# Cross-attention keys of eleven head pairs: from four-chunk products inside the pair loop to seven block products in a stage before it

### What does this kernel compute?

```python
x = _rmsnorm(hidden_states, ln_weight)
h_q = (x @ w_q.T).reshape(b, lq, H, DH)                  # H = 32, DH = 128
h_k = (key_value_states @ w_k.T).reshape(b, lk, H, DH)
h_v = (key_value_states @ w_v.T).reshape(b, lk, H, DH)
score = jnp.einsum('bqhd,bkhd->bhqk', h_q, h_k) + position_bias[None]
score = jnp.where(m, score, -jnp.inf)
score = jax.nn.softmax(score, axis=-1)
attn = jnp.einsum('bhqk,bkhd->bqhd', score, h_v).reshape(b, lq, H * DH)
out = attn @ w_out.T
```

### Which lines change?

The keys of pairs 0 to 4 are now the early ones, projected during layer 0 as before. Those of pairs 5 to 15 are projected in a new stage between layer 0 and the loop, each pair as seven block products of two chunks (42 matmuls), with weight sums and their cut on GpSimd and ScalarE and seven adds on VectorE; four sums of context blocks are made once during layer 0. The four key tiles of a pair go to HBM. The loop loads the keys of every pair from there and projects none. All queries take the seven-product form, so pair 0 differs from the others only in its missing output tiles, and pairs 1 to 15 share one body; the queries' second PSUM bank is 1 instead of 4. The input sums for the queries and the second half of the third normalisation and its transposes lie in the new stage. The order of the key weights in memory follows the blocks.

```diff
--- before.py
+++ after.py
...
-EARLY_LAST = EARLY_TILES - 2
+LATER = PAIRS - EARLY
...
+        cs_hi = [cut(R, 2048 * n, 2, HALF) for n in range(4)]
+        cs_lo = [cut(R, 2048 * n + 1024, 2, HALF) for n in range(4)]
+        km_hi = [R[:, 8192:9216], R[:, 12288:13312]]
+        km_lo = [R[:, 9216:10240], R[:, 13312:14336]]
+        kt_hi, kt_lo = R[:, 10240:11008], R[:, 11008:11776]
+        kp_raw = [RAW1[:, WK * BLK:(WK + 1) * BLK], kraw.rearrange("p a b -> p (a b)")]
+        kp_t = RAW1[:, WO * BLK:WO * BLK + 768]
+        kp_out = [F[:, n * HALF:(n + 1) * HALF] for n in range(4)]
+        kp_u = F[:, 2048:2560]
 
 
...
+            def later_weights(j):
+                if j >= 2:
+                    sp.wait_ge(km_ready, j - 1)
+                sp.dma_start(kp_raw[j % 2], weights[EARLY + j, :, WK * BLK:(WK + 1) * BLK]).then_inc(ld_kp[j % 2], 16)
+
+            def later_spill(j, u, added):
+                sp.wait_ge(kp_added, 7 * j + added)
+                sp.dma_start(kd[4 * (EARLY + j) + u], kp_out[u]).then_inc(kp_spilled[u], 16)
+
...
+            for j in range(LATER):
+                if j + 2 < LATER:
+                    later_weights(j + 2)
+                if j == LATER - 1:
+                    sp.wait_ge(kt_ready, LATER)
+                    first_block(WO)
+                    for u in range(2):
+                        sp.wait_ge(spilled[0], 8 * EARLY_TILES)
+                        sp.wait_ge(spilled[1], 8 * EARLY_TILES)
+                        sp.dma_start(kst[:, u, :], kd[u]).then_inc(ld_k[u], 16)
+                for u, added in ((0, 1), (1, 4), (3, 6), (2, 7)):
+                    later_spill(j, u, added)
+
...
+            def ctx_sum(n, a, b, op):
+                pool.tensor_tensor(cs_raw[:, n], a, b, op).then_inc(cs_in, 1)
+
+            def ctx_low(n, count):
+                pool.wait_ge(cs_hi_s, count)
+                pool.tensor_tensor(cs_lo[n], cs_raw[:, n], cs_hi[n].bitcast(F32), ALU.subtract).then_inc(cs_ready, 1)
+
+            C_11, C_12 = rawT[:, 0:2, 0:HALF], rawT[:, 2:4, 0:HALF]
+            C_21, C_22 = rawT[:, 0:2, HALF:T], rawT[:, 2:4, HALF:T]
+
             early_split(0)
             early_split(1)
             half_root(1, 0)
             early_split(2)
             half_root(1, 1)
             early_split(3)
+            for c in range(DC):
+                pool.wait_ge(ld_ctxT[c], 16)
+            ctx_sum(0, C_21, C_22, ALU.add)
+            ctx_sum(2, C_11, C_21, ALU.subtract)
+
...
+            def later_sums(j):
+                w11, w21, w22, w12 = (kp_raw[j % 2][:, n * 256:(n + 1) * 256] for n in range(4))
+                t3, t2, t4 = (kp_t[:, n * 256:(n + 1) * 256] for n in range(3))
+                t1 = w12
+                pool.wait_ge(ld_kp[j % 2], 16 * (j // 2) + 16)
+                if j > 0:
+                    pool.wait_ge(kt_ready, j)
+                pool.tensor_tensor(t3, w22, w12, ALU.subtract).then_inc(kp_t_s, 1)
+                pool.wait_ge(kp_t_s, j * 4 + 1)
+                pool.tensor_tensor(t1, w12, w11, ALU.subtract).then_inc(kp_t_s, 1)
+                pool.wait_ge(kp_t_s, j * 4 + 2)
+                pool.tensor_tensor(t2, w22, t1, ALU.subtract).then_inc(kp_t_s, 1)
+                pool.wait_ge(kp_t_s, j * 4 + 3)
+                pool.tensor_tensor(t4, w21, t2, ALU.subtract).then_inc(kp_t_s, 1)
+
+            def later_main_lo(j):
+                pool.wait_ge(km_hi_s, j + 1)
+                pool.tensor_tensor(km_lo[j % 2], kp_raw[j % 2], km_hi[j % 2].bitcast(F32), ALU.subtract
+                                   ).then_inc(km_ready, 1)
+
+            def later_t_lo(j):
+                pool.wait_ge(kt_hi_s, j + 1)
+                pool.tensor_tensor(kt_lo, kp_t, kt_hi.bitcast(F32), ALU.subtract).then_inc(kt_ready, 1)
+
...
+            later_sums(0)
+            later_main_lo(0)
+            later_t_lo(0)
+            later_sums(1)
+            third_root(0)
+            later_main_lo(1)
+            third_root(1)
+            for j in range(1, LATER):
+                later_t_lo(j)
+                if j + 1 < LATER:
+                    later_sums(j + 1)
+                    later_main_lo(j + 1)
+                if j == 3:
+                    v_lo(0)
+                if j == LATER - 3:
+                    pool.wait_ge(y_ready, B)
+                    weight_sums(0)
+            q_main_lo(0)
...
+            def later_main_high(j):
+                act.wait_ge(kp_t_s, 4 * j + 2)
+                if j >= 2:
+                    act.wait_ge(kp_done, 7 * (j - 2) + 4)
+                copy(km_hi[j % 2], kp_raw[j % 2]).then_inc(km_hi_s, 1)
+
+            def later_t_high(j):
+                act.wait_ge(kp_t_s, 4 * j + 4)
+                if j >= 1:
+                    act.wait_ge(kp_done, 7 * j)
+                copy(kt_hi, kp_t).then_inc(kt_hi_s, 1)
+
+            def later_first(j):
+                act.wait_ge(kp_done, 7 * j + 1)
+                if j > 0:
+                    act.wait_ge(kp_added, 7 * j)
+                copy(kp_u, PS[KP_BANKS[0]]).then_inc(kp_copied, 1)
+
+            def later_fifth(j):
+                act.wait_ge(kp_done, 7 * j + 3)
+                if j > 0:
+                    act.wait_ge(kp_spilled[3], 16 * j)
+                copy(kp_out[3], PS[KP_BANKS[2]]).then_inc(kp_copied, 1)
+
+            later_main_high(0)
+            later_t_high(0)
...
+            def later_add(j, n, o, a, b, needs):
+                if needs > 0:
+                    dve.wait_ge(kp_added, 7 * j + needs)
+                dve.tensor_tensor(o, a, b, ALU.add).then_inc(kp_added, 1)
+
+            def kp_ps(j, n):
+                dve.wait_ge(kp_done, 7 * j + n + 1)
+                return PS[KP_BANKS[n]]
+
+            def later_adds_1(j):
+                dve.wait_ge(kp_copied, 2 * j + 1)
+                if j > 0:
+                    dve.wait_ge(kp_spilled[0], 16 * j)
+                later_add(j, 1, kp_out[0], kp_ps(j, 1), kp_u, 0)
+                dve.wait_ge(kp_copied, 2 * j + 2)
+                if j > 0:
+                    dve.wait_ge(kp_spilled[1], 16 * j)
+                later_add(j, 2, kp_out[1], kp_ps(j, 3), kp_out[3], 0)
+
+            def later_adds_2(j):
+                later_add(j, 3, kp_u, kp_ps(j, 4), kp_u, 1)
+                later_add(j, 4, kp_out[1], kp_out[1], kp_u, 3)
+                later_add(j, 5, kp_u, kp_ps(j, 5), kp_u, 4)
+                later_add(j, 6, kp_out[3], kp_out[3], kp_u, 5)
+                if j > 0:
+                    dve.wait_ge(kp_spilled[2], 16 * j)
+                later_add(j, 7, kp_out[2], kp_ps(j, 6), kp_u, 5)
+
...
+            def s_low(n, count):
+                dve.wait_ge(s_hi_s, count)
+                dve.tensor_tensor(s_lo[n], s_raw[n], f(s_hi[n]), ALU.subtract).then_inc(s_ready, 1)
+
+            def s_op(n, a, b, op, done=False):
+                settle()
+                step(dve.tensor_tensor(s_raw[n], a, b, op))
+                if done:
                     settle()
-                    last = step(dve.tensor_tensor(o, o, term, op))
-                settle()
-                dve.sem_inc(s_in, 1)
-
-            def s_step(n):
-                if n > 0:
-                    s_low(n - 1)
-                    dve.wait_ge(s_ready, n)
-                if n == 0:
-                    chain(ra, f(X_21[0]), ALU.add, f(X_22[0]), (ALU.add, f(X_21[1])), (ALU.add, f(X_22[1])))
-                elif n == 1:
-                    chain(rb, f(X_11[0]), ALU.subtract, f(X_21[0]), (ALU.add, f(X_11[1])), (ALU.subtract, f(X_21[1])))
-                elif n == 2:
-                    chain(rb, ra, ALU.subtract, f(X_11[0]), (ALU.subtract, f(X_11[1])))
-                elif n == 3:
-                    chain(ra, f(X_12[0]), ALU.subtract, rb, (ALU.add, f(X_12[1])))
-
-            def pair(i, first=False, last=False, early=False, plain=False):
+                    dve.sem_inc(s_in, 1)
+
...
+            for j in range(LATER):
+                later_adds_1(j)
+                if j == 0:
+                    dve.wait_ge(xn_ready, 3 * B)
+                    for b in half(1):
+                        attention_residual(b)
+                later_adds_2(j)
+                if j == 0:
+                    settle()
+                    dve.wait_ge(rms_ready, 2)
+                    for b in half(1):
+                        attention_input(b)
+                if j == 1:
+                    for b in half(1):
+                        lo_T(grp(LN3_T, b), b, xT_hi, xT_lo)
+                if j == 2:
+                    for b in half(0):
+                        attention_residual(b)
+                    settle()
+                if j == 3:
+                    s_op(S_1, f(X_21[0]), f(X_22[0]), ALU.add)
+                    s_op(S_1, s_raw[S_1], f(X_21[1]), ALU.add)
+                if j == 4:
+                    s_op(S_1, s_raw[S_1], f(X_22[1]), ALU.add, done=True)
+                    s_op(S_2, s_raw[S_1], f(X_11[0]), ALU.subtract)
+                if j == 5:
```

(192 more changed lines are left out.)

353 lines of the change are left out of this document (135 added, 218 removed).

### Where does the old version spend its time?

How to read it: one execution, slowest core, us unless ns; L and a number is a source line. 1 busy time by engine, 2 the same in 40 slices (tenths; PEclk the granted TensorE clock), 3 DMA queues, 4 the chain that set the end, 5 groups by cost and what they waited for, 6 DMA issues and landing times.

```text
span 1124.0 us, 18409 instructions
## 1 busy us (share of the span) xinstructions
PE 1108.6 (99%) x6346; PEld 964.0 (86%) x6346; DVE 624.5 (56%) x1602; ACT 446.3 (40%) x1078; POOL 374.3 (33%) x268
## 2 busy tenths in 40 slices
PE   9999999999999999999999999999999998999998
PEld 7788888988999988888889898888888886888886
DVE  5745855866556644444443444434444467687675
ACT  4361354454344444343434343434444344222221
POOL 4250233443443442333335342424333221122121
PEclk9999999999999999999999999999999999999999
DMA  9350002032022210111102020101010021213312
GB/s 344 107 175 32 20 29 83 27 90 80 29 87 89 60 58 24 56 39 41 61 19 79 9 70 23 56 23 56 23 56 23 28 84 57 103 66 112 112 56 75
DMA packets 26574, 74.81 MB, mean 67 GB/s; under 512 B 3872, under 2 KB 5920, under 8 KB 26416
## 3 DMA queue, kind: packets, MB, share of 16 engines
q1 hardware_dynamic: 26336, 74.38, 20.1%
q10 hardware_dynamic: 208, 0.04, 0.0%
HBM read 67.07 MB, written 7.34 MB: 66 GB/s over the span
## 4 chain that ended last, share of the span: by engine, by line
PE 95%; DVE 2%; issue 1%; ACT 1%; DMA 1%; POOL 0%; DVEq 0%; POOLq 0%; ACTq 0%
PE psum L1348 26%; PE psum L1350 26%; PE psum L1349 26%; PE psum L1626 5%; PE psum L1525 5%; PE psum L1491 2%; PE psum L1365 1%; PE psum L1372 1%; PE psum L1470 1%; DMA k_early<-kst 1%; DVE X L1336 0%; DVE xT_lo L904 0%; PE psum L1424 0%; ACT XN L649 0%; PE psum L1425 0%
## 5 line engine op out<-in xcount | busy, mean ns | idle before, releaser
L537 POOL TENSOR_TENSOR R<-RAW,R 128x1024 fp32r<-128x1024 f32 (+1 forms) x70 | 141.8, 2042 | 303.6 <-ACT R L640 303.6
L1348 PE MATMUL psum<-R 128*128 128x512 f32 x404 | 163.0, 403 | 1.7 <-DVE R L904 1.4
L1350 PE MATMUL psum<-R 128*128 128x512 f32 x404 | 157.9, 391 | 0.0
L1349 PE MATMUL psum<-R 128*128 128x512 f32 x404 | 157.8, 391 | 0.0
L1192 DVE CUSTOM_DVE_ANT_0 RAW<-psum,RAW 128x128 f32<-128x128 f32 x256 | 59.2, 288 | 165.7 <-PE psum L1626 165.4
L1348 PE MATMUL psum<-R,cT 128*128 128x256 f32 x512 | 148.3, 290 | 0.0
L1350 PE MATMUL psum<-R,cT 128*128 128x256 f32 x512 | 144.7, 283 | 0.0
L1349 PE MATMUL psum<-R,cT 128*128 128x256 f32 x512 | 144.7, 283 | 0.0
L593 POOL TENSOR_TENSOR RAW<-RAW 128x512 f32<-128x512 f32 x64 | 82.8, 1295 | 172.1 <-DVEq L1197 172.1
L640 ACT ACTIVATE R<-RAW 128x1024 fp32r<-128x1024 f32 (+2 forms) x128 | 96.9, 796 | 100.2 <-DVE RAW L1316 66.2
L1146 DVE SCALAR_TENSOR_TENSOR X<-psum,gate,X 128x512 f32<-128x512 f32 x128 | 92.6, 744 | 79.2 <-PE psum L1350 79.0
(11 more groups left out here) (178 smaller groups left out, 2236.4 us busy)
## 6 DMA issues: line engine op xcount, KB each, us to landing
RAW<-in_weights SPq DMA_DIRECT2D x59, 512.0 KB, 4.1
RAW<-in_words SPq DMA_DIRECT2D x11, 773.0 KB, 4.4
RAW<-in_scales SPq DMA_DIRECT2D x11, 768.0 KB, 5.7
k_early<-kst SPq DMA_DIRECT2D x20, 256.0 KB, 2.2
kst<-k_early SPq DMA_DIRECT2D x20, 256.0 KB, 2.7
kraw<-in_weights SPq DMA_DIRECT2D x10, 256.0 KB, 4.7
RAW<-in_ctxT SPq DMA_DIRECT2D x4, 512.0 KB, 6.8
RAW<-in_ctx SPq DMA_DIRECT2D x1, 2048.0 KB, 13.1
```

Source lines behind the costliest of these rows:

```text
L537: pool.tensor_tensor(lo, raw, hi.bitcast(F32), ALU.subtract).then_inc(w_ready[part], 1)
L1348: pe.matmul(o, wh, mh, start=first, stop=False)
L1349: pe.matmul(o, wh, ml, start=False, stop=False)
L1350: return pe.matmul(o, wl, mh, start=False, stop=last)
```

### How long did it take before?

| | |
|---|---|
| time, median of 3 runs | 1124.96 us (1124.39 to 1125.14) |
| the profiled execution's own time | 1125.81 us |
| its span in the profile | 1124.0 us |
| PE busy | 1108.6 us (99%), 6346 matmuls |
| DVE busy | 624.5 us (56%) |
| ACT busy | 446.3 us (40%) |
| POOL busy | 374.3 us (33%) |
| share of PE in the chain that ended last | 95% |
| granted TensorE clock, mean | 0.998 |
| DMA | 74.81 MB, mean 67 GB/s |

### Faster or slower?

Change in run time: +0.98%.

The change makes the kernel slower: 1135.94 us against 1125.05 us on the same chip, ratio 1.0098 (95% interval 1.0081 to 1.0116). The forecast was 1110.3 us, faster.

What follows compares the result with a forecast made beforehand. The prediction took TensorE to bound the kernel, by the number of its matmuls at their start pace: 1125.0 - 17.7 for 78 fewer matmuls + 3 for stalls in the new stage = 1110.3 us, between 1105.5 and 1118.

Steps and rivals of the forecast that it cites:

- TensorE bounds the kernel and counts by starts: Whole kernel: matmuls cost 0.227 us each by start pace, not 0.39 us duration; 78 fewer on the path save 17.7 us.
- The loop with loaded keys leaves TensorE no gap: Loop: TensorE busy in all 100 us of the stretch; keys moved out cost TensorE the same before it.
- Both fit: New stage, per pair: GpSimd some 7.5 us, VectorE 4.8 plus up to 3, within TensorE's 9.5 us.
- The reuse of three banks is close: New stage: a pair's last three adds, 2.1 us, must end before the next pair's second product; 0.1 to 0.2 us a pair.
- 3 us of stalls in all: New stage: bank reuse per pair, plus 2 us at the first two pairs and where the stage meets pair 0.
- The strongest way to slower: New stage: ScalarE and GpSimd chain, one summed-weights buffer, over 11.3 us a pair, eating 20 us; about 1128 us; slower 0.05.
- The sum: Whole kernel: 1125.0 - 17.7 + 3 = 1110.3 us, from matmuls saved and stalls in the new stage.

### Why was the prediction wrong?

The change was forecast to save 14.7 us (1110.3 us) and cost 10.9 (1135.94). The main cause: while GpSimd runs an operation that reads SBUF, VectorE's instructions with two operands in SBUF do not proceed, and the new stage puts both kinds side by side in the one place where TensorE has nothing else to do. Of the 22 adds of key products with both operands in SBUF, the 13 that started within an operation of GpSimd ended 0.54 to 0.56 us after it, and the other 9 took 0.69 us. VectorE needed 104.3 us in the stage instead of the 79.9 us that the same instructions take when GpSimd's work is cut to 8 columns. With that cut the kernel took 1117.55 us where the kernel before took 1125.56; with the work it took 1135.94 where the kernel before took 1125.05. The stage ran for 131.4 us instead of the 106.5 us that its matmuls need, which eats the 17.7 us saved and 7 more; 2.6 us more are lost ahead of the stage.

The Trainium skill, page "SBUF — State Buffer", section "Who interferes with whom", says: "A DVE instruction with two SBUF inputs contends with a GpSimd instruction that reads SBUF, not with one that only writes it". The runs agree: with about 91 us of GpSimd time in the stage, the adds with two SBUF operands took 1.32 us when GpSimd subtracted and 0.695 us when it filled with zeros. For VectorE's two-port modes the same section says that whoever issues first gets the shared pair of ports for the whole instruction. The trace shows the same pattern for these adds: an add of 0.69 us that met a subtraction ended 0.55 us after it, 2.60 us after its own start.

Point by point:

- TensorE bounds the kernel and counts by starts, 0.227 us a matmul, so 78 fewer are worth 17.7 us: right. With GpSimd's work in the stage and VectorE's side work there (a residual and the input sums for the queries) cut to 8 columns and a fourth PSUM bank for the products, the stage took 107.0 us for 106.5 worked out, and the kernel 1111.72.
- The loop with loaded keys leaves TensorE no gap: right, TensorE is busy for 100 of 100 us from 500 to 600 us.
- "Both fit" in the new stage, VectorE's seven adds at 0.69 us and GpSimd's 7.5 us a pair: this is the step that failed. The two were costed one by one. The 0.69 us came from a row whose add has one operand in PSUM; adds 4 and 6 of a pair's seven, the input sums and the residual have both in SBUF. Those adds took 1.32 us on average and up to 2.6. With 7.5 us of GpSimd and up to 8 of VectorE in 9.5, much of the one has to run beside the other.
- The reuse of three banks is close, 0.1 to 0.2 us a pair: the right place and the wrong size. Adds 3 to 7 took 6.7 us where TensorE waited longest (196.30 to 202.96 us) instead of the 3.4 of five times 0.69, and TensorE waited up to 2.7 us at a time. With a fourth bank alone, so that a product waits for an earlier add, the kernel took 1131.13 us, 4.8 less.
- 3 us of stalls in all, in the stage and where it meets the loop: mis-sized, 24.9 us in the stage alone.
- The strongest way to slower, 11.3 us a pair through the chain of copies, sums and cuts on ScalarE and GpSimd with one buffer of sums: the stage ran at 11.9 us a pair, but not by this way. TensorE waited once for GpSimd's low parts, 1.2 us, and 14.0 us for VectorE's adds.
- The sum had no term for layer 0, as if the new sums of context blocks cost nothing there: a second miss. They keep GpSimd busy from 34.7 to 46.7 us, and four small scalings of VectorE stand still beside them:

```profile
38.65 8.09 DVE L1050 TENSOR_SCALAR F<-XN,rsum 128x128 f32<-128x128 f32 x4
```

```profile
37.20 2.41 POOL L523 TENSOR_TENSOR cs_raw<-RAW,cs_raw 128x1024 f32<-128x1024 f32 x1
39.57 7.09 POOL L527 TENSOR_TENSOR R<-cs_raw,R 128x1024 fp32r<-128x1024 f32 x3
```

Before the change the same four took 0.86 us in all:

```profile
41.37 0.86 DVE L975 TENSOR_SCALAR F<-XN,rsum 128x128 f32<-128x128 f32 x4
```

After the change each of the four ends 0.07 to 0.08 us after one of GpSimd's operations, one scaling to each operation. The last add of layer 0's mixture comes 2.6 us later than before. These scalings read one tensor from SBUF. The Trainium skill, the same page and section, counts such operations (`tensor_scalar`) among those that can take the shared port pair in a two-port mode; the trace agrees in that they stand still. No run shows whether they were in such a mode. That these 8 us make the 2.6 us is read from the order of the timeline, not tested by a run.

- VectorE's side work in front of the adds is the second cause. With the residual and the input sums cut and GpSimd at full work the kernel took 1126.36 us, the stage 122.3. The parts do not add up one by one: cutting GpSimd's work alone took 18.5 us off the stage, the side work alone 9.0, the bank alone 5.3, and all three in one kernel 24.4 of 24.9. They overlap, since the side work is itself stretched by GpSimd, and the fourth bank for the most part moves the place where late adds are waited for.

### What carries over to other kernels?

Before work is moved to GpSimd or VectorE, look at where the operands lie, not only at the durations: two engines that each fit into a period can fail to fit together, when VectorE reads two operands from SBUF and GpSimd reads SBUF too. A product that TensorE no longer does comes back as additions; in a stage where TensorE has nothing else to run, the chain of those additions has to be shorter than the slack at its worst, not at its median. A row taken as a price should have the same operand places as the new instruction and the same neighbour running.

### What did the runs show of the hardware?

- Both engines pay. In the new stage GpSimd's 256-column sums took 0.73 to 1.67 us. Where an add with two SBUF operands had started first, it kept its 0.69 us and GpSimd's subtraction, begun within it, took 2.21 us instead of 1.84. In the kernel with unrelated reading work on GpSimd, its 8-column low parts, 0.20 us when free, took up to 1.25.
- The granted TensorE clock fell to 0.50 behind a wait, its lower level of 1.2 GHz, and the matmuls then start 0.43 us apart instead of 0.227. From 177.5 to 180.5 us:

```profile
177.50:180.50 3.00, 3.00 (x8) 2.31 (x7) 2.43 (x4) 0.04 (x1) 1.62 (x3) 0.50 0.96 250
```

  Before it fell TensorE had waited 2.23 us for an add. There are two such stretches in the stage, behind waits of 2.31 and 2.23 us for an add, and they cost about 3 us together; the longest wait, 2.67 us, had none behind it. With GpSimd's work and VectorE's side work cut and a fourth bank the clock stayed at 1.00 in the stage. With the fourth bank alone it did too in the profiled execution, though waits of up to 1.7 us for adds were left; the three other executions of that kernel show a mean clock of 0.993 to 0.995 and took 1.4 to 2.9 us longer.
